# Splitting the first two row tiles ahead of the first two graph blocks on VectorE

## What was changed

`blocks(0)` and `blocks(1)` no longer run before the loop: `blocks(0)` runs in unit 0 and `blocks(1)` in unit 3, as the later ones already run in units 7, 11 and so on. `add_bias(3)` follows the splits of tiles 0 and 1 instead of standing between the two blocks.

```diff
@@ -1630,9 +1630,6 @@
             factors(3)
             row_factors(3)
             fusion_weights()
-            blocks(0)
-            add_bias(3)
-            blocks(1)
 
             def prepare(t):
                 s = t % RING
@@ -1671,7 +1668,9 @@
 
             def beside(u):
                 k = u // 4
-                if u % 4 == 3 and 1 <= k and k + 1 < NQ:
+                if u == 0:
+                    blocks(0)
+                if u % 4 == 3 and k + 1 < NQ:
                     blocks(k + 1)
                 if u % 4 == 0 and 0 <= k - 1 < NQ:
                     take_s(k - 1)
@@ -1764,6 +1763,7 @@
             for t in range(AHEAD):
                 split_high(t, by_pool(t))
                 split_low(t, t + 1)
+            add_bias(3)
             for u in range(2 * PHASE):
                 t = u // 2
                 dve.wait_ge(e_ready, u + 1)
```

## The computation

```python
def _graph_conv(x, adj, W, b):
    A = adj + jnp.eye(n, dtype=adj.dtype)
    ...
    norm_adj = dinv[:, :, None] * A * dinv[:, None, :]
    support = jnp.einsum('bnd,de->bne', x, W)
    out = jnp.einsum('bnm,bme->bne', norm_adj, support) + b
    return jax.nn.relu(out)
...
logits = xt @ Wr + br
top_p, top_idx = jax.lax.top_k(jax.nn.softmax(logits, axis=-1), TOP_K)
weights = top_p / top_p.sum(axis=-1, keepdims=True)
...
h = jax.nn.gelu(jnp.einsum('end,edh->enh', xe, W1) + b1[:, None, :], approximate=False)
y = jnp.einsum('enh,ehd->end', h, W2) + b2[:, None, :]
...
out = (weights[:, :, None] * sel).sum(axis=1)
...
x = x + _L0_gnn_ref(_layernorm(x, axis=-1), adj, ...)
x = x + _L0_ffn_ref(_layernorm(x, axis=-1), ...)
```

## Baseline

| what | value |
|---|---|
| time, median of 3 runs | 738.04 us (735.29 to 741.2) |
| time of the profiled execution | 737.1 us |
| span of the profiled execution | 735.4 us |
| TensorE matmul busy | 642.7 us (87%) |
| VectorE busy | 571.8 us (78%) |
| ScalarE busy | 521.0 us (71%) |
| GpSimd busy | 417.7 us (57%) |
| mean granted TensorE clock | 0.941 |

### Its profile

The page is one execution under the profiler, slowest core; times in us unless marked ns, Lnnn a source line. Parts: engine busy times, 40 slices in busy tenths (PEclk is TensorE's granted clock), DMA queues, the critical chain, the costliest instruction groups (busy, mean ns, idle before and its releaser), DMA issues.

```text
span 735.4 us, 27134 instructions
## 1 busy us (share of the span) xinstructions
PE 642.7 (87%) x9273; PEld 603.9 (82%) x9273; DVE 571.8 (78%) x1792; ACT 521.0 (71%) x1076; POOL 417.7 (57%) x515
## 2 busy tenths in 40 slices
PE   1858432898999998999979899999999999999994
PEld 1635132788999997998969899999999999999994
DVE  5697960799866689879978999888887787778774
ACT  3863562767566666657767868888888888888883
POOL 4177761035756423477778668886755554564562
PEclk9977557899999999999999999999999999999997
DMA  9994498655576964886876756896844444645320
GB/s 264 259 233 181 153 337 247 216 154 169 148 183 199 170 152 122 227 204 171 236 178 215 213 168 180 288 358 227 320 131 122 123 138 131 215 138 158 102 88 15
DMA packets 107370, 138.52 MB, mean 188 GB/s; under 512 B 26320, under 2 KB 82648, under 8 KB 107024
## 3 DMA queue, kind: packets, MB, share of 16 engines
q1 hardware_dynamic: 88896, 114.18, 52.5%
q0 software_dynamic: 16000, 21.33, 10.9%
q10 hardware_dynamic: 2384, 1.86, 1.1%
HBM read 206.52 MB, written 32.75 MB: 325 GB/s over the span
## 4 chain that ended last, share of the span: by engine, by line
PE 67%; DVE 13%; POOL 8%; issue 5%; DMA 3%; ACT 1%; SPq 1%; POOLq 0%; DVEq 0%; ACTq 0%
PE bank L1163 9%; PE bank L1162 8%; PE bank L1164 8%; PE bank L1178 8%; PE bank L1179 8%; PE bank L1177 8%; POOL pay_rows L627 7%; PE bank L995 4%; PE bank L983 3%; DVE split_w L1658 2%; PE bank L1072 2%; PE bank L1173 2%; DVE stat L1288 2%; PE bank L1006 1%; PE bank L970 1%
## 5 line engine op out<-in xcount | busy, mean ns | idle before, releaser
L666 POOL DMA_INDIRECT out<-pay x156 | 175.2, 1123 | 186.0 <-DVE pay L1653 107.8
L847 ACT ACTIVATE pay<-bank 128x512 f32<-128x512 f32 x312 | 187.4, 601 | 109.0 <-PE bank L1164 105.2
L1658 DVE SCALAR_TENSOR_TENSOR split_w<-pay,split_w 128x512 f16<-128x512 f32 x312 | 215.3, 696 | 55.2 <-ACT split_w L852 53.9
L852 ACT ACTIVATE split_w<-pay 128x512 f16<-128x512 f32 x312 | 194.5, 624 | 0.0
L627 POOL DMA_INDIRECT pay_rows<-pay,slot x128 | 134.4, 1050 | 44.3 <-issue 36.0
L1162 PE MATMUL bank<-pay,stage 128*128 128x128 f16 x728 | 134.0, 220 | 1.2 <-DVE split_w L1658 1.2
L1163 PE MATMUL bank<-pay,stage 128*128 128x128 f16 x728 | 134.3, 222 | 0.0
L1164 PE MATMUL bank<-pay,stage 128*128 128x128 f16 x728 | 133.5, 219 | 0.0
L1178 PE MATMUL bank<-stage,split_w 128*128 128x128 f16 x728 | 131.8, 220 | 0.0
L1179 PE MATMUL bank<-stage,split_w 128*128 128x128 f16 x728 | 131.8, 220 | 0.0
L1177 PE MATMUL bank<-stage,split_w 128*128 128x128 f16 x728 | 131.7, 219 | 0.0
(11 more groups left out here) (227 smaller groups left out, 1651.4 us busy)
## 6 DMA issues: line engine op xcount, KB each, us to landing
stage<-w_blocks SPq DMA_DIRECT2D x182, 544.0 KB
split_w<-w_blocks SPq DMA_DIRECT2D x130, 544.0 KB
pay<-pay_rows SPq DMA_DIRECT2D x158, 66.5 KB
w_blocks<-split_w SPq DMA_DIRECT2D x8, 512.0 KB
out<-pay POOLq DMA_INDIRECT x156
stage<-in_L_ffn_W SPq DMA_DIRECT2D x1, 2048.0 KB
stage<-in_L_ffn_W SPq DMA_DIRECT2D x4, 512.0 KB, 10.6
pay_rows<-pay,slot POOLq DMA_INDIRECT x128, 3.4
```

Source lines behind the costliest of these rows:

```text
L666: nc.gpsimd.indirect_dma_start(out=out_rows, out_offset=bass.IndirectOffsetOnAxis(ap=prow[s][:, TOKEN:TOKEN + 1].bitcast(I32), axis=0), in ...
L847: nc.scalar.activation(hid[v % 4], hid_bank[v % 3][:, :], ACT.Gelu, scale=1.0 / S4096).then_inc(gelu_ready, 1)
L852: nc.scalar.activation(hh[v % 4], hid[v % 4], ACT.Copy, scale=S64).then_inc(high_ready, 1)
L1658: V.scalar_tensor_tensor(out=hl[v % 4], in0=hid[v % 4], scalar=S64, in1=hh[v % 4], op0=ALU.mult, op1=ALU.subtract).then_inc(split_ready, 1)
```

## Timing with the edit

New time over old: 0.9942, so faster.

The changed kernel took 734.01 us (median of 20 runs, 732.47 to 739.43) against 738.61 us for the kernel before, timed beside it. The ratio is 0.9942, with a 95% interval of 0.9925 to 0.9959. By this ratio that is 4.3 us less (3.0 to 5.5 us). The profiled execution took 733.07 us.

The account below looks back on a forecast made before the run. The prediction took the start of the tile pipeline, not any engine's load, to set the pace around the change: 4.4 us gained less 0.7 us charged is 3.7 us, so 738.0 - 3.7 = 734.3 us, range 731.0 to 738.3.

Parts of the forecast that it names:

- Its main claim: Start of the tile pipeline: VectorE's wait for both packs delays TensorE's first transpose; splitting rows before building blocks brings it 4.4 us earlier.
- The rival of the prediction: Units 3 to 20: VectorE or queued weight loads use up the head start, leaving 0.78 us in unit 3; 738.8 us.
- The gate becomes tile 1's rows, and the first transpose comes 4.4 us earlier.: Before the loop: rows normalised at 124.64 us, then 0.69 us and bias 0.35 us; first transpose at 125.7, not 130.04 us.
- Block 0 is ready at 128.3 us, before TensorE comes to the graph's first product.: Unit 0: block 0 can still be ready at 128.3 us, before TensorE reaches the graph's first product after two units.
- Block 1 in unit 3 costs 0.7 us of a full VectorE.: Unit 3: block 1 takes 0.78 us on a VectorE busy 9.52 of 10 us; 0.7 us charged.
- Afterwards TensorE keeps the shift.: After the start: TensorE is nearly full and keeps the 3.7 us gained, giving 734.3 us.
- The forecast of 3.7 us: Whole kernel: 4.4 us from the earlier first transpose less 0.7 us for block 1 in unit 3.

## Looking back

### Why the prediction was right, and where it was not

The prediction was 734.3 us, and 734.01 us was measured. That the two lie 0.3 us apart is in part luck: the prediction started from 738.0 us for the kernel before, which took 738.61 us beside the changed one, and several of its steps were off. Its main claim is shown: the gain comes from taking the wait for the two adjacency packs off TensorE's first transpose. With that wait alone put back, and every piece of work left in its new place, the kernel took 739.22 us, 0.20% more than the kernel before (0.02 to 0.38% more), and all the gain of 0.58% was gone. With the blocks built right behind the splits, ahead of the loop, it took 733.94 us, a ratio of 0.9952 to the kernel before against 0.9942 for the change: the order alone gives the gain. The rival of the prediction, that waits use up the whole head start and the time comes to 738.8 us, fell, though waits did use up a part.

Point by point:

- **The gate becomes tile 1's rows, and the first transpose comes 4.4 us earlier.** The gate was named rightly, its time was not a fixed one. In the profiled execution of the changed kernel tile 1's rows were normalised from 119.13 us on, not from 124.17 us, and the first transpose came at 120.81 us and not 130.04 us: 8.7 us earlier, when both traces are counted from the same mark ahead of the change (9.2 us by the raw times). In the trace of the variant with the blocks right behind the splits, the rows came late again (122.85 us), and the first transpose was 4.1 us earlier, near the forecast. What makes these rows land early or late stays open.
- **Block 0 is ready at 128.3 us, before TensorE comes to the graph's first product.** The first half held, the second failed. Block 0 was ready at 127.9 us, but TensorE was there before it: with the early first transpose it was done with two units at about 124.7 us and stood 3.29 us. Two things held block 0 until 127.17 us. VectorE splits tile 2 ahead of it in unit 0, and tile 2's rows landed 8.42 us after their issue, at 125.75 us; and the last part of block 0's own pack landed at 127.12 us. In the trace with 48 additional matmuls of TensorE ahead of that product, the pack was what ended the wait. So the wait for the pack was taken off the first transpose, but with so early a start it came back in front of the graph's first product, and the lead went from 8.7 to 5.2 us. With the first transpose only 4.1 us earlier, in the variant with the blocks right behind the splits, TensorE didn't wait there at all.
- **The clock was not in the sum at all.** TensorE was granted half the full clock (1.2 of 2.4 GHz) from before the loop. Work, a pause of 3.29 us and work again left it there until about 133.2 us, and the two graph products with the unit between them took 5.9 us instead of 3.4 us: 2.5 us more. With 48 additional matmuls in the pause the clock was full by about 124.8 us and the same stretch took 3.3 us. The Trainium skill, page "TensorE: Matmul & The Clock Gate", section "HAM oscillation — how this bites in real kernels", says that waits between bursts of matmuls bring the clock back to its half rate. The pause of 3.29 us can't show such a fall, as the clock had not risen before it. What the trace shows is that behind the pause TensorE worked for 5.3 us before the clock rose.
- **Block 1 in unit 3 costs 0.7 us of a full VectorE.** In this trace it cost nothing: the lead was 2.7 us before unit 3 and 2.7 us behind it. Block 1 took 0.77 us at 133.40 us, and the low part of unit 3's rows still waited 1.31 us for ScalarE afterwards, at 139.04 us. VectorE was 9.28 of 10 us busy from 140 us on, but the slack lay just before.
- **Afterwards TensorE keeps the shift.** It did: 2.7 us at 144, at 169, at 205 and at 292 us of the changed kernel's trace.

The forecast of 3.7 us (4.4 less 0.7) thus met a measured 4.3 us (3.0 to 5.5) while its terms were off in both directions. By the profiled pair the sum is 8.7 - 3.5 - 2.5 = 2.7 us; by the trace of the variant whose rows came late it is 4.1 - 0.1 = 4.0 us. The spans of the profiled pair differ by 4.1 us: 0.6 us lie ahead of the mark, 2.7 us are the shift, and 0.8 us came after 292 us, where the program is the same. Of other kernels' traces that stretch takes 440.1 to 441.4 us (440.5 before, 439.7 after), so 0.8 us there can be chance. How often each course of the start occurs among unprofiled executions was not measured.

How much the early start itself is worth stays between bounds. With the start held until tile 2's rows were there, 6.6 us later, the kernel took 737.32 us, a ratio of 0.9980 to the kernel before, or about 2.8 us more than with the change; that is neither nothing nor 6.6 us.

### What to carry to other kernels

Ahead of a pipeline's first instruction an in-order engine should do only what that instruction needs: work whose data come later, however short, puts its whole wait in front of the start. When such a wait is taken away, follow the head start to the next thing that joins the path (here block 0, whose pack landed no sooner than before), and count the clock: units that run early into a pause may give back in slow matmuls what they gained. Work that stands in a busy stretch is not for that reason on the path; look at what its engine waits for right behind it.

### What the runs showed of the hardware that was not expected

**The same small load landed at two times some 5 us apart.** SyncE loads the rows of tiles 0 to 3 (66.5 KB each), and ScalarE issues one load of 1792 KB at the same time, which took 10.0 us to land. Where ScalarE's issue led that of tile 1's rows by 0.4 us or more (115.68 against 116.09 us before the change; 114.03 against 114.67 us with the blocks right behind the splits), tile 1's rows were normalised 11.1 and 11.2 us after the mark. Where it led by 0.1 us (115.58 against 115.70 us in the changed kernel), it was 6.7 us. In the other three traces it led by 0.35 us (the packs awaited) and 0.1 us (the pause filled) or came 0.3 us later (the start held), and tile 1's rows were normalised at 5.2 to 5.7 us. No run moved that load by itself, and 0.35 us on one side and 0.4 us on the other are close, so this is a reading of six traces, not shown as a cause. The Trainium skill, page "DMA: Bandwidth & Descriptors", section "Issuing engines are not separate DMA queues", says that transfers issued by different engines run on the same DMA engines and interleave. No run here shows the interleaving by itself; the windows of the changed kernel show the DMA engines 82 to 100% busy from 122 to 126 us.

**The clock fell after a wait of under 2 us in some executions and not in others.** The second graph product L983 near 170 us follows the same wait for VectorE in every kernel here. After waits of 1.94 to 1.96 us it took 1.58 us at the full clock in four of them, the changed kernel among them; after 1.94 us it took 2.56 us at a falling clock with the start held:

```profile
171.93 2.56 PE L983 MATMUL bank<-zs,gw 128*128 128x400 f32 x4 [1.94 <-DVE gpost L1461]
```

In the other trace with the fall, that with the pause filled, the clock fell 1.4 us after the wait. In both, some 1.6 us of lead were lost with it (from 1.0 to -0.7 us, and from 5.4 to 3.8 us). Nor was the time from the first transpose to the full clock the same: 3.4 to 4.0 us in four kernels, and 6.1 us with the start held, though TensorE made no pause longer there than in the others.
